# A recurrent stage that takes its mean squares in four narrow matmuls and spreads rstd over the partitions by DMA

### What does this kernel compute?

```python
def layer_norm(x, w):
    mu = jnp.mean(x, axis=-1, keepdims=True)
    var = jnp.mean(jnp.square(x - mu), axis=-1, keepdims=True)
    return (x - mu) * jax.lax.rsqrt(var + EPS) * w
...
for l in range(n_layer):
    h = layer_norm(x, ln1_w[l])
    prev = time_shift(h)
    k, v, r = ...            # three projections of mixes of h and prev; r through a sigmoid
    wkv = wkv_scan(k, v, time_decay[l], time_first[l])
    x = x + jnp.einsum('btc,oc->bto', r * wkv, tm_o_w[l])
    h = layer_norm(x, ln2_w[l])
    prev = time_shift(h)
    kk = jnp.einsum('btc,fc->btf', h * cm_mix_k[l] + prev * (1 - cm_mix_k[l]), cm_k_w[l])
    vv = jnp.einsum('btf,of->bto', jnp.square(jax.nn.relu(kk)), cm_v_w[l])
    rr = jax.nn.sigmoid(...)
    x = x + rr * vv
return layer_norm(x, lnf_w)
```

### What does the change do?

The mean square of 512 tokens is made by four matmuls with 32 columns of `avg`, each over 128 tokens and onto 32 partitions of its own, so that its result is 128x128 instead of 128x512. ScalarE's logarithm and exponential work on that. SyncE then stores one partition of each group of 32 (four rows of 128 values, 2 KB) to a tensor in memory, and loads the row of 512 values back onto all 128 partitions (256 KB); the multiplications wait for that load. This is done for both normalisations of a turn and for that of the end. The second half of the squares behind the rectifier moves from VectorE to ScalarE. All places are new, so that every engine has a new order of steps.

```diff
     LOW, GAP, RANGE = -1e38, 40.0, -40.0
+    flat_rows = nc.dram_tensor("L2_attn_rstd", (6, CT), F32, kind="Internal").ap()
     with ExitStack() as ctx:
...
         sqa, rsa, sqb, rsb = (s.sb(x, [P, CT]) for x in ("sqa", "rsa", "sqb", "rsb"))
+        va, vb, ve = (s.sb(x, [P, P]) for x in ("va", "vb", "ve"))
         hp1, hp2 = s.sb("hp1", [P, NB, S1]), s.sb("hp2", [P, NB, S1])
...
             "z_mm", "xc3"))
+        kept1, kept2, ekept, wide1, wide2, ewide = (s.sem(x) for x in ("kept1", "kept2", "ekept", "wide1", "wide2", "ewide"))
         er_mm, esq2, evar2, eln2, ers2, eclosed = (s.sem(x) for x in ("er_mm", "esq2", "evar2", "eln2", "ers2", "eclosed"))
...
 
+            def keep(small, at, kept):
+                sp.dma_start(flat_rows[at:at + 1, :].rearrange("o (j c) -> (o j) c", j=4), small[0:P:32, :]).then_inc(kept, 16)
+
+            def widen(wide, at, landed):
+                sp.dma_start(wide, flat_rows[at:at + 1, :].to_broadcast([P, CT])).then_inc(landed, 16)
+
+            def keep1(m):
+                sp.wait_ge(rs1, m + 1)
+                if m >= 2:
+                    sp.wait_ge(wide1, 16 * (m - 1))
+                keep(va, m % 2, kept1)
+
+            def widen1(m):
+                sp.wait_ge(kept1, 16 * (m + 1))
+                if m:
+                    sp.wait_ge(h1, m)
+                widen(rsa[:], m % 2, wide1)
+
+            def keep2(m):
+                sp.wait_ge(rs2, m + 1)
+                if m >= 2:
+                    sp.wait_ge(wide2, 16 * (m - 1))
+                keep(vb, 2 + m % 2, kept2)
+
+            def widen2(m):
+                sp.wait_ge(kept2, 16 * (m + 1))
+                if m:
+                    sp.wait_ge(h2, m)
+                widen(rsb[:], 2 + m % 2, wide2)
+
+            def end_keep(m):
+                e = m - TURNS
+                sp.wait_ge(ers2, e + 1)
+                if e >= 2:
+                    sp.wait_ge(ewide, 16 * (e - 1))
+                keep(ve, 4 + e % 2, ekept)
+
+            def end_widen(m):
+                e = m - TURNS
+                sp.wait_ge(ekept, 16 * (e + 1))
+                if e:
+                    sp.wait_ge(eclosed, e)
+                else:
+                    sp.wait_ge(ab_arg, TURNS)
+                    sp.wait_ge(g_raw, TURNS)
+                widen(tokens(mm[:]), 4 + e % 2, ewide)
+
+            interleaved((0, TURNS, 0, PERIOD, ((-26.99, keep1), (-20.23, widen1), (31.24, keep2), (39.06, widen2))),
+                        (TURNS, NT, END, END_PERIOD, ((-21.47, keep1), (-12.61, widen1), (-2.83, end_keep), (2.00, end_widen))))
+
         @block.tensor
         def _(pe):
+            def mean_square(to, squares):
+                for j in range(4):
+                    r = pe.matmul(to[32 * j:32 * j + 32, :], avg[:, 0:32], squares[:, j * P:(j + 1) * P], start=True, stop=True)
+                return r
+
             def variance1(m):
...
                     pe.wait_ge(ln1, m)
-                pe.matmul(ps[:, 0, :], avg[:], sqa[:], start=True, stop=True).then_inc(var1_mm, 1)
+                mean_square(ps[:, 0, 0:P], sqa).then_inc(var1_mm, 1)
 
...
                 pe.wait_ge(sq2, m + 1)
-                pe.matmul(ps[:, 1, :], avg[:], sqb[:], start=True, stop=True).then_inc(var2_mm, 1)
+                mean_square(ps[:, 1, 0:P], sqb).then_inc(var2_mm, 1)
 
...
                     pe.wait_ge(xc3, m)
-                    pe.wait_ge(srb, m)
+                    pe.wait_ge(relu, 2 * m)
                 for a in (2 * half, 2 * half + 1):
...
                     pe.wait_ge(rc, TURNS)
-                pe.matmul(ps[:, 4, :], avg[:], rmix[:], start=True, stop=True).then_inc(evar2, 1)
+                mean_square(ps[:, 4, 0:P], rmix).then_inc(evar2, 1)
 
             interleaved((0, TURNS, 0, PERIOD, (
-                            (-4.1, variance1), (15.7, keys), (18.4, values), (22.3, receptance), (39.6, output),
-                            (44.8, variance2), (54.9, lambda m: hidden(m, 0)), (54.2, receptance2),
-                            (60.2, lambda m: hidden(m, 1)), (63.6, lambda m: contract(m, 0)),
-                            (65.1, lambda m: contract(m, 1)), (70.0, centred))),
-                        (TURNS, NT, END, END_PERIOD, ((-1.7, variance1), (11.9, end_sum), (14.7, end_variance2))))
+                            (-14.67, variance1), (9.28, keys), (16.35, values), (20.75, receptance), (37.00, output),
+                            (44.29, variance2), (68.41, lambda m: hidden(m, 0)), (65.73, receptance2),
+                            (72.36, lambda m: hidden(m, 1)), (75.32, lambda m: contract(m, 0)),
+                            (78.39, lambda m: contract(m, 1)), (81.94, centred))),
+                        (TURNS, NT, END, END_PERIOD, ((-14.38, variance1), (10.82, end_sum), (14.31, end_variance2))))
 
...
                 if m:
-                    act.wait_ge(h1, m)
-                act.activation(rsa[:], ps[:, 0, :], ACT.Ln, bias=eps).then_inc(ln1, 1)
+                    act.wait_ge(kept1, 16 * m)
+                act.activation(va[:], ps[:, 0, 0:P], ACT.Ln, bias=eps).then_inc(ln1, 1)
                 act.wait_ge(ln1, m + 1)
-                act.activation(rsa[:], rsa[:], ACT.Exp, scale=-0.5).then_inc(rs1, 1)
+                act.activation(va[:], va[:], ACT.Exp, scale=-0.5).then_inc(rs1, 1)
 
...
                 if m:
-                    act.wait_ge(h2, m)
-                act.activation(rsb[:], ps[:, 1, :], ACT.Ln, bias=eps).then_inc(ln2, 1)
+                    act.wait_ge(kept2, 16 * m)
+                act.activation(vb[:], ps[:, 1, 0:P], ACT.Ln, bias=eps).then_inc(ln2, 1)
                 act.wait_ge(ln2, m + 1)
-                act.activation(rsb[:], rsb[:], ACT.Exp, scale=-0.5).then_inc(rs2, 1)
+                act.activation(vb[:], vb[:], ACT.Exp, scale=-0.5).then_inc(rs2, 1)
 
...
 
-            def squared(m):
-                act.wait_ge(relu, 2 * m + 1)
-                act.activation(rl[:, 0:2, :], rl[:, 0:2, :], ACT.Square).then_inc(sra, 1)
+            def squared(m, half):
+                act.wait_ge(relu, 2 * m + 1 + half)
+                part = rl[:, 2 * half:2 * half + 2, :]
+                act.activation(part, part, ACT.Square).then_inc((sra, srb)[half], 1)
 
...
                 if e:
-                    act.wait_ge(eclosed, e)
-                else:
-                    act.wait_ge(ab_arg, TURNS)
-                    act.wait_ge(g_raw, TURNS)
-                act.activation(tokens(mm[:]), ps[:, 4, :], ACT.Ln, bias=eps).then_inc(eln2, 1)
+                    act.wait_ge(ekept, 16 * e)
+                act.activation(ve[:], ps[:, 4, 0:P], ACT.Ln, bias=eps).then_inc(eln2, 1)
                 act.wait_ge(eln2, e + 1)
-                act.activation(tokens(mm[:]), tokens(mm[:]), ACT.Exp, scale=-0.5).then_inc(ers2, 1)
+                act.activation(ve[:], ve[:], ACT.Exp, scale=-0.5).then_inc(ers2, 1)
 
             interleaved((0, TURNS, 0, PERIOD, (
-                            (-21.7, square1), (13.2, half_mixed_r), (5.9, half_mixed_k), (-6.4, rstd1), (26.1, exp_r), (26.2, ln_r),
-                            (24.1, ln_denominator), (16.4, exp_ab), (16.9, exp_g), (30.2, reciprocal),
-                            (37.0, square2), (39.2, rstd2), (44.3, half_mixed), (42.1, half_mixed_r2), (52.5, lambda m: rectified(m, 0)), (53.7, squared),
-                            (56.8, lambda m: rectified(m, 1)),
-                            (56.0, exp_rr), (59.1, ln_rr), (59.9, sigmoid_rr))),
-                        (TURNS, NT, END, END_PERIOD, ((-12.6, square1), (-2.2, rstd1), (7.8, end_square2), (12.9, end_rstd2))))
+                            (-30.90, square1), (2.69, half_mixed_r), (-1.98, half_mixed_k), (-15.27, rstd1), (18.75, exp_r), (19.10, ln_r),
+                            (20.37, ln_denominator), (6.59, exp_ab), (10.68, exp_g), (24.07, reciprocal),
+                            (30.75, square2), (40.10, rstd2), (54.60, half_mixed), (53.71, half_mixed_r2), (59.93, lambda m: rectified(m, 0)), (62.88, lambda m: squared(m, 0)), (66.04, lambda m: squared(m, 1)),
+                            (64.34, lambda m: rectified(m, 1)),
+                            (62.44, exp_rr), (66.67, ln_rr), (71.02, sigmoid_rr))),
+                        (TURNS, NT, END, END_PERIOD, ((-29.49, square1), (-19.03, rstd1), (2.57, end_square2), (5.74, end_rstd2))))
 
...
             def normal2(m):
-                pool.wait_ge(rs2, m + 1)
+                pool.wait_ge(wide2, 16 * (m + 1))
                 if m:
...
             pool.wait_ge(w_steps, 1)
-            staggered(TURNS, PERIOD, (28.1, numerator), (19.2, denominator), (30.1, denominator_r), (34.9, quotient), (39.3, normal2))
+            staggered(TURNS, PERIOD, (-3.40, numerator), (-12.34, denominator), (-2.27, denominator_r), (4.24, quotient), (23.37, normal2))
 
...
             def normal1(m):
-                dve.wait_ge(rs1, m + 1)
+                dve.wait_ge(wide1, 16 * (m + 1))
                 if m > TURNS:
...
 
```

(20 more changed lines are left out.)

### What did one profiled run look like?

The page is one execution under the profiler, slowest core; times in us unless marked ns, Lnnn a source line. Parts: engine busy times, 40 slices in busy tenths (PEclk is TensorE's granted clock), DMA queues, the critical chain, the costliest instruction groups (busy, mean ns, idle before and its releaser), DMA issues. The chain is left out here.

```text
span 4706.2 us, 101446 instructions
## 1 busy us (share of the span) xinstructions
PE 4295.5 (91%) x37343; PEld 2857.4 (61%) x37343; DVE 3386.1 (72%) x5243; ACT 3132.8 (67%) x5627; POOL 2002.4 (43%) x2268
## 2 busy tenths in 40 slices
PE   8999879898979996999999998789979999999888
PEld 6767656566767774344444444567657767776665
DVE  7978777466765335999999995733369966666748
ACT  6878777476774334999999997732258844444356
POOL 3444344114415771555555550077724412222327
PEclk9999989899989998999999999899989999999999
DMA  3000000000021114000000001211130000000110
GB/s 109 3 2 3 2 1 1 1 1 14 3 62 40 53 52 120 0 1 1 1 1 1 1 1 50 82 48 52 53 93 3 3 1 2 2 2 2 58 57 37
DMA packets 123884, 119.28 MB, mean 25 GB/s; under 512 B 19472, under 2 KB 103952, under 8 KB 122640
## 3 DMA queue, kind: packets, MB, share of 16 engines
q1 hardware_dynamic: 106000, 77.11, 5.3%
q0 software_dynamic: 17408, 35.69, 2.5%
HBM read 82.34 MB, written 30.41 MB: 24 GB/s over the span
## 5 line engine op out<-in xcount | busy, mean ns | idle before, releaser
L1759 POOL DMA_INDIRECT L_ffn_xg<-L_ffn_xrows,L_ffn_take x272 | 263.4, 968 | 282.6 <-DVE L_ffn_take L2054 200.4
L2945 POOL TENSOR_TENSOR L_xattn_E<-L_xattn_E,L_xattn_rz 128x1024 f32<-128x1024 f32 x64 | 123.7, 1933 | 473.0 <-DVE L_xattn_rz L3165 473.0
L1823 PEld LDWEIGHTS L_ffn_ps<-L_ffn_early_down,L_ffn_mT 128*128 128x128 f32 x1904 | 248.1, 191 | 105.2 <-issue 78.4
L1765 POOL DMA_INDIRECT L_ffn_yrows<-L_ffn_yo,L_ffn_put x272 | 268.3, 987 | 100.0 <-issue 60.1
L2453 POOL TENSOR_TENSOR L_attn_dn<-L_attn_ex,L_attn_den 128x504 f32<-128x504 f32 x64 | 130.2, 2034 | 355.9 <-issue 264.9
L1803 PE MATMUL L_ffn_ps<-L_ffn_up,L_ffn_xT 128*128 x544 | 258.3, 557 | 18.5 <-issue 8.7
L1823 PE MATMUL L_ffn_ps<-L_ffn_early_down,L_ffn_mT 128*128 x1904 | 259.4, 276 | 2.5 <-DVE L_ffn_yo L2084 1.3
L2248 PE MATMUL L_attn_ps<-L_attn_mix,L_attn_wck 128*128 128x512 f32 x512 | 240.6, 592 | 0.0
L1913 ACT ACTIVATE L_ffn_mT<-L_ffn_ps 128x512 f32<-128x512 f32 x136 | 81.2, 597 | 236.9 <-PE L_ffn_ps L1812 236.9
L2263 PE MATMUL L_attn_ps<-L_attn_rl,L_attn_wcv 128*128 128x512 f32 x512 | 234.5, 600 | 0.0
L334 POOL TENSOR_TENSOR L_attn_Kbd<-L_attn_Kt,main_head_of_row 128x1024 f32<-128x1024 f32 x64 | 121.1, 1892 | 255.1 <-issue 244.9
(11 more groups left out here) (619 smaller groups left out, 13552.0 us busy)
## 6 DMA issues: line engine op xcount, KB each, us to landing
L_ffn_row_hot<-L_ffn_yrows SPq DMA_DIRECT2D x32, 256.0 KB, 2.9
L_ffn_col_hot<-L_ffn_yrows SPq DMA_DIRECT2D x32, 256.0 KB, 3.3
L_ffn_w<-in_L_ffn_e_W SPq DMA_DIRECT2D x32, 256.0 KB, 4.6
L_ffn_xrows<-L_ffn_xtok SPq DMA_DIRECT2D x42, 192.0 KB, 2.1
L_ffn_xg<-L_ffn_xrows,L_ffn_take POOLq DMA_INDIRECT x272, 2.5
L_ffn_yrows<-L_ffn_yo,L_ffn_put POOLq DMA_INDIRECT x272, 2.3
main_x<-in_xT SPq DMA_DIRECT2D x8, 512.0 KB, 7.5
main_ctx<-in_ctxT SPq DMA_DIRECT2D x4, 1024.0 KB, 11.6
```

Source lines behind the costliest of these rows:

```text
L1759: pool.indirect_dma_start(xg[t % RING][:], None, xrows, bass.IndirectOffsetOnAxis(ap=take[:, t:t + 1], axis=0)) \
L1765: pool.indirect_dma_start(yrows, bass.IndirectOffsetOnAxis(ap=put[:, t:t + 1], axis=0), yo[t % RING][:], None).then_inc(scattered[t % RING ...
L1823: g = pe.matmul(ps[1][:, 3, 0:P], mT[u][0:rows[a], a * P:(a + 1) * P], down[a][:, bass.ds(at, P)], start=(a == 0), stop=(a == FT - 1))
L2945: pool.tensor_tensor(E[u][:, j], E[u][:, j], rz[u][:, j].rearrange("p (a o) -> p a o", o=1).to_broadcast([P, 8, P]), ALU.mult).then_inc(no ...
```

### What were the times without the change?

| | |
|---|---|
| time, median of 3 runs | 4709.54 us (4705.95 to 4714.29) |
| profiled execution, its span | 4706.2 us |
| PE, PEld busy over the span | 91%, 61% |
| DVE, ACT, POOL busy over the span | 72%, 67%, 43% |
| recurrent stage | about 1859 to 2895 us of the span |

### What happened to the run time?

The kernel now needs 2.2% more time.

The changed kernel takes 4815.63 us (median of 4 runs, 4792.68 to 4830.98), the kernel before 4709.11 us in the same runs; the ratio is 1.0223 with a 95% interval of 1.0188 to 1.0259. It is slower, where 4680 us, faster, was forecast. The profiled execution took 4830.78 us (span 4829.0). The four runs are two pairs, 4792.68 and 4800.48 us against 4830.78 and 4830.98; the trace is of the longer pair, and what differs in the shorter one stays open.

What follows compares the result with a forecast made beforehand. ScalarE was taken to become the limit, with a period near 14.0 us; 4709.5 - 36 (64 shorter turns) + 7 (start and end stage) = 4680 us, range 4655 to 4714.

Steps and rivals of the forecast that it cites:

- VectorE falls to about 13.4 us: In each of the 64 turns, VectorE loses its square of 1.22 us and falls to about 13.4 us.
- ScalarE would be the limit near 14.0 us: In each turn ScalarE's work drops from 14.1 to about 13.9 us and, with small gaps, sets a period near 14.0.
- TensorE falls to 13.6: In each turn sixteen narrow passes, about 0.7 us, replace mean squares of 1.7 us; TensorE falls to about 13.6 us.
- In the steady part the new order leaves room for the trip: In steady turns the new order leaves room for rstd's store and load, about 5 us together.
- the forecast's strongest way to the other side: Single buffers and in-order queues leave 1 us uncovered per turn: about 4745 us; slower by over 0.2% had chance 0.15.
- 7 us at both ends: First store queued behind weight loads at the start, single wide buffer in the end stage: together 7 us lost.
- 36 won against 7 lost: Turns 0.5 to 0.6 us shorter save about 36 us over 64 turns; start and end stage lose 7 us.

Runs made afterwards that it cites:

- the kernel with the small loads: Changed kernel, but a turn's two rstd loads fill 8 partitions instead of 128, the other 120 holding a constant; 4761.36 us, ratio 1.0107.

### Why was the prediction wrong?

**The main cause.** The change gave every engine a new order, and in it three of VectorE's operations with two inputs in SBUF, the on-chip memory, start just behind GpSimd operations in nearly every turn and are held: they have started, with no idle time before them, and do not get on until GpSimd's operation has ended. They last 2183, 1755 and 1431 ns on average instead of 1216, 740 and 685, 2.7 us more in a turn; a fourth, held before as well, grew from 1087 to 1153. VectorE is busy for 240 of 240 us, so the turn is 16.26 us instead of 14.65, though VectorE has an operation of 1.22 us less to do. Over 64 turns that is 104 of the 123 us by which the profiled execution is longer (4829.0 against 4706.2 us). With GpSimd's operations cut to 8 columns, and all the rest of the change in place, the three lengths returned (1216, 744, 684 ns), the turn fell to 14.19 us and the kernel to 4703.9 us. With nothing changed but GpSimd's second normalisation, put behind its sum for the denominator instead of ahead of it, the scan of 2183 ns was back at 1.21 us, another scan, which GpSimd now met, rose from 1.21 to 2.32, and the turn was 15.70 us. The trace of the changed kernel is one of the longer executions; two others took 4793 and 4800 us, and neither was traced.

**Step that failed: VectorE falls to about 13.4 us.** The sum took one square of 1.22 us from VectorE's busy time and kept the lengths of all its other operations, as if they were properties of the instruction. They held for the old order alone. Measured, VectorE was busy for all of a turn of 16.26 us. The work itself was sized right: 224 of 240 us busy in a turn of 14.19 is 13.3 us once nothing is held. The kernel before showed the sign: GpSimd's sum of two 128x504 tiles lasted 2031 ns and another of the same size 1706, where 1262 is what it takes alone. GpSimd waited there already, and it was the engine with time to spare. The forecast never looked at GpSimd. The groups of the kernel before (us, mean ns):

```profile
L2453 POOL TENSOR_TENSOR L_attn_dn<-L_attn_ex,L_attn_den 128x504 f32<-128x504 f32 x33 | 67.0, 2031 | 137.4 <-issue 137.4
L2475 POOL TENSOR_TENSOR L_attn_gv<-L_attn_gv,L_attn_num 128x504 f32<-128x504 f32 x33 | 56.3, 1706 | 4.7
```

**ScalarE would be the limit near 14.0 us.** Its work was sized about right: with GpSimd short, 230 of 240 us in a turn of 14.19 is 13.6 us, 13.9 was said. Where nothing is held, TensorE sets the turn instead, busy for all of the 240 us. The turn before, put at 14.5 us from 33 turns in 480 us, is 14.65.

**TensorE falls to 13.6.** A narrow mean square was put at 0.35 us from matmuls of 256 columns. It measured 0.55, against 0.86 for the wide one. Both together save 0.6 us a turn where 1.0 was said. The eight narrow passes do overlap; but 0.09 us goes by between the full pass ahead and the first of them, and the full pass behind them takes 0.53 us instead of 0.43. The Trainium skill, "TensorEngine Tiling (Array Packing)", section "Key Properties", says that changing the tiling mode drains the engine; the gaps agree with that, but no run here took the drain by itself.

**In the steady part the new order leaves room for the trip.** Right. The trip is the store of rstd to memory and its load back. VectorE has no idle time in the steady stretch, and with short GpSimd operations the turn was 14.19 us with both trips in it. In the old order the turn with the trips was 20.8 us, 6 more than before, and the kernel took 5118 us; TensorE's granted clock was also lower there, 0.86 to 0.89 over the turns. The order that hides the trip is the one that brings the holds: with the new order but wide mean squares and no trip the kernel took 4796.6 us, 22 of them in an end stage that this experiment had lengthened. So the forecast's strongest way to the other side, 1 us of the trip uncovered on ScalarE in every turn (4745 us), was not what happened either.

**7 us at both ends.** Too small: 8.9 at the start and 14.0 in the end stage. At the start the first store stands behind the weight loads on SyncE's queue, as said: 30 loads are issued from 1860.25 us on, and the store at 1874.89. In the last eight turns of the end stage the first product comes every 3.5 to 3.9 us before and every 4.9 to 7.1 us after, as it waits for a load:

```profile
2968.99 0.69 DVE L2586 TENSOR_TENSOR L_attn_hp<-L_attn_xw,L_attn_rsa 128x512 f32<-128x512 f32 x1 [2.92 <-DMA L_attn_rsa<-L_attn_rstd]
...
2969.97 0.69 DVE L2699 TENSOR_TENSOR main_x<-L_attn_ps,L_attn_mm 128x512 f32<-128x512 f32 x1 [0.29 <-DMA L_attn_mm<-L_attn_rstd]
...
2970.66 0.39 SPq L2202 DMA_DIRECT2D L_attn_rsa<-L_attn_rstd  x1
...
2974.56 0.69 DVE L2586 TENSOR_TENSOR L_attn_hp<-L_attn_xw,L_attn_rsa 128x512 f32<-128x512 f32 x1 [3.90 <-DMA L_attn_rsa<-L_attn_rstd]
```

ScalarE's work in that stage did shrink, from 32.4 of 38 us to 15.0 of 51, and it brought nothing, as the trip is on the path. TensorE's granted clock was 0.75 there, and 1.00 before.

**Had there been no hold,** the forecast would still have been too low. With GpSimd short in both kernels they take 4703.9 us changed and 4704.8 (one run) before: 18.3 us are won in the turns and 23.8 lost at the start and the end stage, and the rest of the kernel is 4.2 us shorter in the traces. The forecast had 36 won against 7 lost. Of the 104 us lost in the turns with GpSimd's operations whole, the order accounts for 69: with wide mean squares and no trip the 64 turns took 1048.6 against 979.5 us. The other 35 come with the narrow mean square and the trip, which shifts when GpSimd's normalisation starts; that they are holds too is what the lengths say, and no run took them apart.

### What carries over to other kernels?

Where GpSimd works beside a VectorE that fills the turn, the order of steps is part of each operation's length. Compare groups of the same shape: one that lasts longer than its twin, with no idle time before it, may be held, as the scan of 2183 ns beside one of 1211 was. Ask in the timeline who started first, and see that it is the engine that is full. A round trip that steady turns hide is still paid wherever the pipeline runs dry, so a direct path in a short end stage is worth a try; no run here did that alone.

### What did the runs show of the hardware that was not expected?

A scan of 128x512 that takes 1.21 us was held to 2.32 us by a GpSimd operation that started 0.03 us ahead of it, and a GpSimd operation that started 0.17 us behind a VectorE product took 1.64 us instead of 1.26: a lead of 0.03 us at the start is enough to make the other engine pay. The same program can fall into turns of two kinds, 14.2 and 16.2 us in strict alternation, with identical work in both (the kernel with the small loads). A load of rstd onto 128 partitions from one row of 2 KB landed in 3.2 to 3.4 us, and with 38 GB/s of such loads running VectorE's operations kept their 1216, 744 and 684 ns.
